# A graph network on one core: 32-bit table entries and copied source terms in the edge stages of layers 0 and 1

## What was changed

The window and slot tables are also written to DRAM as 32-bit entries, and layers 0 and 1 load them as rows of their own, so that a register holds one entry: 16 words for four steps in place of 4, with no shift or mask. On PE the four identity products of a step become one, over a tile `terms_of`; ACT fills that tile with one copy per pair out of the slots, two steps ahead, and waits for the gathered rows in PE's place (PE's table of needs moves to ACT). Layer 0 is shown; layer 1 is changed in the same way, with 3 columns in place of 9. Layers 2 and 3 keep the 8-bit tables.

```diff
@@ build_tiles_and_tables
+        win_i = carve("scratch", [CHUNKS, P], I32)
-            sp.wait_ge(rows_ok, 4)
-            for of, dram in ((win_t, win_dram), (slot_t, slot_dram), (block_t, block_dram)):
+            sp.wait_ge(rows_ok, 5)
+            for of, dram in ((win_t[:], win_dram), (slot_t[:], slot_dram), (block_t[:], block_dram),
+                             (win_i, sh.win_wide), (slot_i, sh.slot_wide)):
...
+            v.tensor_copy(win_i, ps_win).then_inc(rows_ok, 1)
@@ class Table
-        self.per_word = 4 if row.dtype == U8 else 2
+        self.per_word = {U8: 4, U16: 2, I32: 1}[row.dtype]
...
+        if self.per_word == 1:
+            return [self.eng.snap(r, min_val=0, max_val=self.high) for r in regs]
         words = [self.eng.snap(r) for r in regs]
+class WideRows:
+    def __init__(self, sb, sem, name):
+        self.win, self.slot = sb(f"{name}_win_wide", [1, TCOLS], I32), sb(f"{name}_slot_wide", [1, TCOLS], I32)
+        self.landed = sem(f"{name}_wide_in")
+
+    def load(self, sp, sh):
+        for to, of in ((self.win, sh.win_wide), (self.slot, sh.slot_wide)):
+            sp.dma_start(to[:], of.rearrange("(a b) -> a b", a=1)).then_inc(self.landed, 16)
@@ attention_edges
+        terms_of = sb("terms_of0", [P, 2, GRP, 9], BF16)
...
         def _(sp):
+            wide.load(sp, sh)
             pace_gathers(sp, sh, 0, summed, slot_free, rows_ready)
@@ scalar
+            slots = slots_of(act, nc, sh, "l0act", wide.slot)
+            needs = Needs(act, nc, "l0act_need", sh.need_all)
+
+            def take_terms(i, m):
+
+                n, b = group(i, m), m % 2
+                if m % 4 == 0:
+                    slots.load(i, m)
+                    needs.load(i, m)
+                found, need = slots.of(m), needs.of(m)
+                at_least(act, z_mm, n - 1)
+                act.wait_ge(rows_ready, need)
+                for u, slot in enumerate(found):
+                    ins = act.copy(terms_of[:, b, u, :], flat_bf[:, bass.ds(slot * (2 * TROW) + 2 * (D + 1), 9)])
+                ins.then_inc(taken, 1)
+
             for n in range(4):
                 rel.load(act, sh, hotT_ok, n, n)
+            act.wait_ge(wide.landed, 32)
+            take_terms(None, 0)
+            take_terms(None, 1)
...
                 weights(n + 1, m + 1)
+                take_terms(i, m + 2)
                 rel.load(act, sh, hotT_ok, n + 4, m + 4)
@@ tensor
-            slots, windows = slots_of(pe, nc, sh, "l0pe", ahead=True), windows_of(pe, nc, sh, "l0pe")
-            needs = Needs(pe, nc, "l0pe_need", sh.need_all)
+            slots = slots_of(pe, nc, sh, "l0pe", wide.slot, ahead=True)
+            windows = windows_of(pe, nc, sh, "l0pe", wide.win)
+            pe.wait_ge(wide.landed, 32)
...
                 if m % 4 == 0:
                     slots.load(i, m)
                     windows.load(i, m)
-                    needs.load(i, m)
-                found, need = list(zip(slots.of(m), windows.of(m))), needs.of(m)
+                found = windows.of(m)
                 pe.wait_ge(hotT_ok, n + 1)
                 at_least(pe, z_ready, n - 1)
-                pe.wait_ge(rows_ready, need)
-                for u, (slot, window) in enumerate(found):
-                    to = zps[:, b, 9 * u:9 * u + 9]
-                    pe.matmul(to, turned.buf[:, b, P * u:P * u + P], window_slice(sh.picks0, window, 9),
-                              start=u == 0, stop=False)
-                    mm = pe.matmul(to, sh.ident_bf[:], flat_bf[:, bass.ds(slot * (2 * TROW) + 2 * (D + 1), 9)],
-                                   start=False, stop=u == GRP - 1)
-                mm.then_inc(z_mm, 1)
+                for u, window in enumerate(found):
+                    pe.matmul(zps[:, b, 9 * u:9 * u + 9], turned.buf[:, b, P * u:P * u + P],
+                              window_slice(sh.picks0, window, 9), start=u == 0, stop=False)
+                pe.wait_ge(taken, n + 1)
+                pe.matmul(zps[:, b, 0:9 * GRP], sh.ident_bf[:], terms_of[:, b].rearrange("p u k -> p (u k)"),
+                          start=False, stop=True).then_inc(z_mm, 1)
@@ vector
-            windows = windows_of(v, nc, sh, "l0")
+            windows = windows_of(v, nc, sh, "l0", wide.win)
+            v.wait_ge(wide.landed, 32)
```

More of the change, by code:

```diff
@@ L282, in build_tiles_and_tables @@
         assert homes["scratch"][1] <= SCRATCH and homes["acc"][1] <= WINDOWS * AROW
+        win_i = carve("scratch", [CHUNKS, P], I32)
+        assert homes["scratch"][1] <= SCRATCH
         win_t, slot_t = sb("win_t", [CHUNKS, P], U8), sb("slot_t", [CHUNKS, P], U8)
@@ L343, in _ @@
                          src[E - LAST:E].rearrange("(a b) -> a b", a=1)).then_inc(src_in, 16)
-            sp.wait_ge(rows_ok, 4)
-            for of, dram in ((win_t, win_dram), (slot_t, slot_dram), (block_t, block_dram)):
-                sp.dma_start(dram.rearrange("(a b) -> a b", b=P), of[:]).then_inc(rows_out, 16)
+            sp.wait_ge(rows_ok, 5)
+            for of, dram in ((win_t[:], win_dram), (slot_t[:], slot_dram), (block_t[:], block_dram),
+                             (win_i, sh.win_wide), (slot_i, sh.slot_wide)):
+                sp.dma_start(dram.rearrange("(a b) -> a b", b=P), of).then_inc(rows_out, 16)
             sp.dma_start(need_dram.rearrange("(a b) -> a b", b=P // GRP), need_t[:]).then_inc(rows_out, 16)
-            sp.wait_ge(rows_out, 64)
+            sp.wait_ge(rows_out, 96)
             for to, dram in ((sh.win_all, win_dram), (sh.slot_all, slot_dram), (sh.need_all, need_dram),
@@ L838, in of, with windows_of, slots_of @@
         return self.eng.to_reg(need)
[L841 to L846, removed]
+def windows_of(eng, nc, sh, name, row=None):
+    return Table(eng, nc, f"{name}_window", sh.win_all if row is None else row, WINDOWS - 1)
+def slots_of(eng, nc, sh, name, row=None, ahead=False):
+    return Table(eng, nc, f"{name}_slot", sh.slot_all if row is None else row, RING - 1, ahead)
+class WideRows:
[5 more added lines that the diff above has]
+            sp.dma_start(to[:], of.rearrange("(a b) -> a b", a=1)).then_inc(self.landed, 16)
 def gathered_count(layer, g):
@@ L952, in attention_edges @@
         zps = ps("zps0", [P, 2, 512])
+        terms_of = sb("terms_of0", [P, 2, GRP, 9], BF16)
+        taken = sem("taken")
         slot_free, rows_ready = sem("slot_free"), sem("rows_ready")
@@ L958, in attention_edges @@
         rel = RelRows(sb, sem, "l0")
+        wide = WideRows(sb, sem, "l0")
         turned = Turned(sb, "l0", None, sh, rel, z_mm, hotT_ok)
@@ L1404, in softmax_edges @@
         zps = ps("zps1", [P, 2, 512])
+        terms_of = sb("terms_of1", [P, 2, GRP, 3], BF16)
+        taken = sem("taken")
         slot_free, rows_ready = sem("slot_free"), sem("rows_ready")
@@ L1411, in softmax_edges @@
         rel = RelRows(sb, sem, "l1")
+        wide = WideRows(sb, sem, "l1")
         turned = Turned(sb, "l1", None, sh, rel, z_mm, hotT_ok)
@@ L1436, in weights, with take_terms @@
                                bias=sh.minus_shift[:, 0:1]).then_inc(a_ready, 1)
+            slots = slots_of(act, nc, sh, "l1act", wide.slot)
+            needs = Needs(act, nc, "l1act_need", sh.need_all)
+            def take_terms(i, m):
+                n, b = group(i, m), m % 2
+                if m % 4 == 0:
+                    slots.load(i, m)
+                    needs.load(i, m)
+                found, need = slots.of(m), needs.of(m)
+                at_least(act, z_mm, n - 1)
+                act.wait_ge(rows_ready, need)
+                for u, slot in enumerate(found):
+                    ins = act.copy(terms_of[:, b, u, :], flat_bf[:, bass.ds(slot * (2 * TROW) + 2 * (D + 1), 3)])
+                ins.then_inc(taken, 1)
             for n in range(4):
                 rel.load(act, sh, hotT_ok, n, n)
+            act.wait_ge(wide.landed, 32)
+            take_terms(None, 0)
+            take_terms(None, 1)
             weights(0, 0)
@@ L1450, in _ @@
         def _(pe):
-            slots, windows = slots_of(pe, nc, sh, "l1pe", ahead=True), windows_of(pe, nc, sh, "l1pe")
-            needs = Needs(pe, nc, "l1pe_need", sh.need_all)
+            slots = slots_of(pe, nc, sh, "l1pe", wide.slot, ahead=True)
+            windows = windows_of(pe, nc, sh, "l1pe", wide.win)
+            pe.wait_ge(wide.landed, 32)
             def terms(i, m):
@@ L1459, in terms @@
                     windows.load(i, m)
-                    needs.load(i, m)
-                found, need = list(zip(slots.of(m), windows.of(m))), needs.of(m)
+                found = windows.of(m)
                 pe.wait_ge(hotT_ok, n + 1)
                 at_least(pe, z_ok, n - 1)
[L1464 to L1471, removed]
+                for u, window in enumerate(found):
+                    pe.matmul(zps[:, b, 3 * u:3 * u + 3], turned.buf[:, b, P * u:P * u + P],
+                              window_slice(sh.picks1, window, 3), start=u == 0, stop=False)
+                pe.wait_ge(taken, n + 1)
```

(6 more changed lines are left out.)

## What the kernel has to compute

```python
# layer 0: three attention heads
e = concatenate([h[src], h[dst]], axis=1)
a_k = exp(relu(e @ W_att_k + b_att_k))            # k = 1, 2, 3
m = (a_1 / att1[dst] + a_2 / att2[dst] + a_3 / att3[dst]) / 3 * mlp(h[src])
h_neigh = segment_sum(m, dst) / max(deg, 1)
out = relu(concatenate([h, h_neigh], axis=1) @ W_c1 + b_c1) @ W_c2 + b_c2
x = layernorm(x + out)

# layer 1: one head, softmax over the edges of a destination
scores = leaky_relu(a_src[src] + a_dst[dst], 0.2)
attn = exp(scores - max(scores))
agg = segment_sum(h[src] * (attn / (segment_sum(attn, dst) + 1e-6)[dst])[:, None], dst)
x = layernorm(x + gelu(layernorm(agg + x)))
# layers 2 (32 relations) and 3 (graph convolution) follow
```

## The kernel as it stood

| | before |
|---|---|
| median of 3 runs | 9805.43 us |
| profiled execution, its own time | 9803.59 us |
| its span in the profile | 9801.8 us |
| mean granted TensorE clock (of full speed) | 0.588; 0.50 in 900 to 2600 us |
| busy PE / DVE / ACT / POOL | 6000.1 / 4737.8 / 1328.7 / 6265.7 us |
| gathers L864, mean of one on POOL | 950 to 973 ns |
| DVE in a step of layer 0: reduce, turned one-hot, four additions, weighting, one-hot | 196, 374, 4 x 288, 566, 291 ns |
| ACT in a step of layer 0: relu, exp | 212, 213 ns |
| windows read: layer 0, layer 1, layer 3 | 900 to 2600, 3100 to 4700, 7800 to 9300 us |

### Its profile

One profiled execution on the slowest core, in us unless ns is written; L12 is line 12 of the kernel. 1 busy time (PEld: TensorE's weight loads), 2 busy tenths in 40 slices (PEclk: granted clock), 3 DMA queues, 4 the chain that ended last, 5 costly groups with the idle time before them and its releaser, 6 DMA issues. The chain is left out here.

```text
span 9801.8 us, 196934 instructions
## 1 busy us (share of the span) xinstructions
PE 6000.1 (61%) x30633; PEld 4594.0 (47%) x30634; DVE 4737.8 (48%) x17867; ACT 1328.7 (14%) x5707; POOL 6265.7 (64%) x6531
## 2 busy tenths in 40 slices
PE   5777777777776666666663466666666444444443
PEld 3555555555554444444442455666665222222222
DVE  5444444444444444444446455555555344444445
ACT  1000000000000000000001344444443000000000
POOL 2666666666336666666662677777775677777772
PEclk6555555555565555555555788888888555555555
DMA  3222222222122222222222222222222212111122
GB/s 118 56 54 54 53 54 54 54 53 54 43 60 55 54 54 53 54 53 53 53 53 52 65 67 67 68 67 67 68 67 72 59 52 52 52 53 53 53 53 73
DMA packets 417438, 575.70 MB, mean 59 GB/s; under 512 B 128187, under 2 KB 304989, under 8 KB 416609
## 3 DMA queue, kind: packets, MB, share of 16 engines
q0 software_dynamic: 208192, 443.77, 18.4%
q10 hardware_dynamic: 135531, 79.84, 2.8%
q1 hardware_dynamic: 73590, 50.89, 1.9%
HBM read 541.00 MB, written 33.06 MB: 59 GB/s over the span
## 5 line engine op out<-in xcount | busy, mean ns | idle before, releaser
L864 POOL DMA_INDIRECT rows<-table_rows,src_all x3224 | 3063.9, 950 | 1346.5 <-issue 936.2
L864 POOL DMA_INDIRECT rows<-table,src_all x1612 | 1538.2, 954 | 928.6 <-issue 446.6
L864 POOL DMA_INDIRECT rows<-x,src_all x1612 | 1569.0, 973 | 491.1 <-issue 491.1
L896 DVE TENSOR_TENSOR acc<-acc,out 128x129 f32 (+2 forms) x6012 | 1688.0, 281 | 167.7 <-DVE acc L896 1.1
L2096 PE MATMUL out<-rows,S 128*32 x4008 | 920.5, 409 | 1110.9 <-SPq L883 1085.0
L2096 PEld LDWEIGHTS out<-rows,S 128*32 128x32 f32 x4008 | 565.7, 157 | 1465.7 <-issue 1343.5
L1803 PE MATMUL per_base<-S,still 128*128 128x128 f32 x4016 | 681.9, 323 | 756.5 <-issue 411.8
L1030 PE MATMUL out<-rows,S 128*128 x4008 | 1044.2, 442 | 124.5 <-issue 116.7
L1484 PE MATMUL out<-rows,S 128*64 x4008 | 990.3, 428 | 124.6 <-issue 124.6
L1803 PEld LDWEIGHTS per_base<-S,still 128*128 128x128 f32 x4016 | 598.1, 228 | 821.3 <-issue 670.2
L1030 PEld LDWEIGHTS out<-rows,S 128*128 128x128 f32 x4008 | 897.6, 329 | 165.9 <-issue 165.9
(11 more groups left out here) (311 smaller groups left out, 5784.1 us busy)
## 6 DMA issues: line engine op xcount, KB each, us to landing
rows<-table_rows,src_all POOLq DMA_INDIRECT x3224
types<-types_tiled ACTq DMA_DIRECT2D x506, 64.0 KB
l_rel_rows<-rel_tiled ACTq DMA_DIRECT2D x1010, 32.0 KB, 1.8
rows<-table,src_all POOLq DMA_INDIRECT x1612
rows<-x,src_all POOLq DMA_INDIRECT x1612
x<-x_all SPq DMA_DIRECT2D x14, 448.0 KB, 2.7
table<-acc ACTq DMA_DIRECT2D x7, 476.0 KB, 3.2
table_rows<-table ACTq DMA_DIRECT2D x7, 476.0 KB, 3.2
```

The lines of the kernel that those rows point to most:

```text
L864: pool.indirect_dma_start(out=rows[:, t % RING, :], out_offset=None, in_=table[:, :], in_offset=bass.IndirectOffsetOnAxis(ap=sh.src_all[:, ...
L896: ins = v.tensor_tensor(to, to, out[0:rows, m % 2, u, 0:width], ALU.add)
```

## Expected

PE was taken to pace layers 0 and 1, then POOL's gathers; 4.15 us a step saves 2442 + 2410 - 2 x 2083 = 686 us, less some 5 us, giving 9120 us, 8980 to 9380 us in 8 of 10 cases.

## Measured

Change in run time: -7.7%.

The kernel takes 9049.94 us after the change (median of 4 runs, 9046.85 to 9052.77) against 9803.83 us before (4 runs, 9799.52 to 9813.48): a ratio of 0.923, 95% interval 0.9214 to 0.9246.

What follows compares the result with a forecast made beforehand.

Steps and rivals of the forecast that it cites:

- What bounded the old step: Layers 0 and 1: PE, not the gathers, paces a step of 4.7 to 4.8 us; its queue computes register addresses between small products.
- The floor: Layers 0 and 1: 1612 gathers at layer 3's 1.25 us each, about 2015 us a layer, at most 822 us to be had.
- PE's new step: PE in layers 0 and 1 after the change: 4.75 - 1.3 + 0.35 = 3.8 us, just below the gathers' 4.0 us.
- terms 1.0 us: PE's small products before the sums: five products without shift or mask take 1.0 us, 1.3 us less than before.
- bigger loads: PE's table loads: two sixteen-word rows every four steps in place of three short ones, about 0.35 us more a step.
- The long load: One table load of sixteen words into registers: about 1.15 us, judged from 0.33 us for four words and 0.60 for eight.
- The three old loads: PE's three short table loads every four steps before the change, with four words taken at 0.33 us.
- The collision of two near sides: Layers 0 and 1: PE at 3.8 us and gathers at 4.0 us collide, so 4.15 us a step, 2083 us a layer.
- the baseline: Layers 0 and 1 before the change: 1612 gathers at 1.515 and 1.495 us each, 2442 and 2410 us.
- 686: Saving in us over layers 0 and 1: 2442 + 2410 - 2 x 2083.
- 5 us were deducted: Cost of the wider tables, some 5 us, taken off the saving in layers 0 and 1.
- The way to slower: ACT's copies at 0.5 us each fall between exp and next terms: step 5.0 us, kernel near 10000 us; slower 0.04.

## Afterwards

### Why the prediction was right, and which terms were off

A step here is the work on four (tile, window) pairs, 502 steps a layer. On PE it is eight small products (five after the change), the terms, and four fp32 products, the sums.

The main cause: before, PE's queue paced layers 0 and 1, because it computed some 22 register instructions among the eight small products of every step; the change takes most of them out, PE's step falls below the gathers', and from there POOL's gathers set the end. Before, a step took 4.79 us and POOL waited 797 us for free slots; after, it takes 4.08 and 4.03 us, and POOL waits for none. With half of the gathers left out in these layers, the kernel before stayed at 9798 us, while the changed one fell to 8167 us: the limit did move from PE to POOL. With the 32-bit entries alone, which keep the eight products and leave 8 of the 22 register instructions, the kernel took 9056.6 us, as good as the 9049.9 us of the whole change: the register instructions were the cost, not the products.

**What bounded the old step.** The prediction read it from the gathers' pace (1.5 us each in layers 0 and 1, 1.25 in layer 3) and from small products that stood 0.33 us apart while one takes 0.18. It was right on both, though in an ordinary step the first three products stand only 0.12 us apart, and the later ones 0.33. Over the 502 steps of layer 0, these rows show the register instructions that stood among the small products, before and after:

```profile
L1014 PEldq ALU_OP  x3514: 32/36/41, 197.3 to 2615.3; - x196
L1014 PEldq FUSED_REGOPS  x2008: 46/46/51, 197.4 to 2615.4; - x183
...
L1016 PEldq ALU_OP  x3514: 32/36/36, 197.5 to 2615.6; - x196
L1016 PEldq FUSED_REGOPS  x2008: 55/60/60, 197.6 to 2615.8; - x183
```

```profile
L1055 PEldq FUSED_REGOPS  x2008: 46/46/51, 193.9 to 2258.0; - x183
```

That is 22 a step, some 0.9 us by their own durations (14 x 36 + 4 x 46 + 4 x 60 ns), and 4 a step after. The durations do not add up to the cost: with the 32-bit entries alone, 14 instructions of 36 ns each were gone from among the small products and 7 from among the sums, 0.76 us in all, and the time from the first small product to the sums fell from 2.31 to 0.89 us where nothing was waited for. Where the other 0.7 us went is not shown. The Trainium skill, "Perfetto Trace Analysis", section "Sequencer Loop", says that a sequencer pushes an engine instruction into a queue and starts executing a control instruction in ucode. This case's trace fits it, if the register instructions are of the second kind: a product that follows several of them starts late, though nothing in the profile holds it.

The TensorE clock is no rival: with the 32-bit entries alone the granted clock was 0.50 in 600 to 1600 us, as before the change (0.50 in 900 to 2600 us), and the gain was the same.

**The floor.** Forecast: 1.25 us a gather, 2015 us a layer. Measured: 1.275 us in layer 0 and 1.253 in layer 1, stages of 2050 and 2022 us. The Trainium skill's "GPSIMD Engine Reference", "8. Key points", says that GpSimd is the only option for indirect DMAs; by that no other queue could take a share of the gathers. No run here tried one.

**PE's new step, the term that was mis-sized.** The prediction put it at 3.8 us: terms 1.0 us, bigger loads 0.35 us a step. Both were too high. Where nothing is waited for, the terms take 0.27 us up to the start of the sums. Right behind a table load the same five products take 0.77 us; so the rest is a lead, which PE's queue gains while the sums run for 2.1 us. The steps before, in PE's timeline of layer 0, and the load of the table of needs, the third of the old loads:

```profile
1509.67 2.08 PE L1030 MATMUL out<-rows,S 128*128 x8 [0.22 <-issue]
...
1515.71 2.08 PE L1030 MATMUL out<-rows,S 128*128 x8 [0.25 <-issue]
...
1517.84 0.19 PE L1016 MATMUL zps<-rows,ident_bf 128*128 x1
1517.97 0.18 PE L1014 MATMUL zps<-picks,l_hotT 32*128 x1
1518.30 0.19 PE L1016 MATMUL zps<-rows,ident_bf 128*128 x1
```

```profile
L832 PEldq TENSOR_LOAD <-need_all x378: 533/538/548, 191.3 to 9653.8; - x189
```

A step with table loads took 6.04 us and an ordinary one 4.31, 1.73 us less; after the change they take 4.33 and 2.28 us, 2.05 us apart: 0.08 us a step more, not 0.35. The long load was estimated well, 1.10 us against 1.15. The three old loads were put too low, at some 0.33 us each, for the table of needs took 0.54: by durations the loads of four steps grew from 1.20 to 2.21 us, 0.25 us a step. The rest of the difference is overlap: after the change the loads start 0.7 us into the sums, before it 1.1 us. PE's own step is thus (3 x 2.28 + 4.33) / 4 = 2.8 us, and with half of the gathers left out PE and DVE together held 3.11 and 3.24 us. This 1.0 us of error did not reach the forecast time, since the gathers' floor lay above either figure.

**The collision of two near sides.** The prediction took 4.15 us a step, for PE at 3.8 and the gathers at 4.0 us would get in each other's way. That step of it failed. The sides were 0.8 us apart or more, and POOL never waited. Nor does nearness alone cost: with the 32-bit entries alone, PE and DVE need 3.68 and 3.79 us a step (measured with half of the gathers left out), only some 0.3 us below the gathers, and that kernel too ran at the floor, 9056.6 us, with no wait of POOL for a slot. That the ring of eight groups evens out the uneven steps is the likely reason; no run changed its depth. Stages of 2050 and 2022 us in place of 2083 are 95 us more saved. Against it, the baseline was read too high: 2442 us from one window of layer 0, and 2410, against 2405 and 2411 us for the whole of the two, 36 us less. So 686 became 745 us. No cost of the wider tables showed outside of the stages: 5 us were deducted for it, and the span gained 5.7 us there. That the forecast came as near as 70 us is thus in part luck, as errors of opposite sign met in it.

**The way to slower.** The prediction feared that ACT's four copies, at 0.5 us each with their addresses, would fall in line between exp and the next terms. This did not occur: a copy takes 200 ns, and in 900 to 2100 us ACT spent 585 us waiting for rows.

**Which half did it.** The prediction did not ask. Either half alone reaches the floor: with 32-bit entries alone 9056.6 us, with ACT's copies and the single product alone 9058.9 us, with both 9049.9 us. With half of the gathers left out, copies alone took 8100 us, both 8167 us, entries alone 8741 us. So the copies are the stronger half, and wide entries on top of them cost 66 us, one run each, where the runs of one kernel lie within 0.2%. The rows say where the wide entries pay and where they cost. In the timelines of layer 0 an ordinary step of PE takes 2.27 us with both and 2.77 with the copies alone; but a step with loads takes 4.31 us against 3.79, and over layers 0 and 1 PE waits 412 us for DVE's weighting against 39 us, as DVE's own load is then 1.10 us in place of 0.34. That these loads are the whole of the 66 us is argued, not shown.

### What to carry to other kernels

A matmul that starts late with nothing in the profile to wait for can be paced by register instructions in its own queue: count them per step, and move them to an idle engine or store entries that need no unpacking. Do not price them by their recorded durations alone, which here made up about half of what their removal gave. Before adding up what such a cure saves, find the next limit from a stage that already runs at it. Charge for a collision of two near limits only with a row that shows one: here 0.3 us between them, with a ring of eight groups, cost nothing. When two cures come together and the kernel ends at a floor, run each alone and with the floor taken away, since at the floor they look alike.

### What the runs showed of the hardware

- A table load into registers took 0.33 us for four words and 1.10 for sixteen on PE, 0.34 and 1.10 on DVE, 0.32 and 1.02 on ACT (the 0.32 with the copies alone), all in layers 0 and 1; eight words of another table took 0.60 us on DVE. Beyond four words that is some 59 to 65 ns a word. The number of words is not all of it: the two words of the table of needs took 0.54 us on PE and 0.50 on ACT, and four words of the slot table 0.75 us on ACT in layer 2. What sets this apart was not tested. The Trainium skill's "DMA: Bandwidth & Descriptors", "Latency and other measured facts", gives about 600 ns as the least that a tensor load takes; the loads of four words here, from SBUF, are shorter, and they decide.
- PE's small products reached a spacing of 0.12 us with 8 register instructions a step among them (32-bit entries alone), against 0.33 us with 22 (the kernel before), at the same granted clock of 0.50, which is the lower of its two levels (1.2 GHz).
- In the stretches read in layer 0 (900 to 2600 us before, 900 to 2100 us after) a gather took 954 ns on POOL before and 973 ns after; layer 1 shows no such rise (955 and 949 ns). Why was not tested.
